# Two transformer layers on eight cores: value product and output's transposes moved behind the scores, and another PSUM bank for the second parity's output

### What does this kernel compute?

```python
x = L0_attn_x                                   # (16, 512, 128)
h = _layernorm(x) * (1 + ca) + sa
x = x + ga * attention_with_memory(h)           # 16 heads, segments of 64: first stage
h = _layernorm(x) * (1 + cb) + sb               # the layers work on h
for l in range(2):                              # 8 heads of 64, window 64
    h1 = shift_token(h)
    q, k, v = split(h1 @ wqkv[l], 3)
    q = l2norm(q) * qs[l]; k = l2norm(k) * ksc[l]
    q, k = rotary_xpos(q, k)
    sim = einsum('bhwid,bhwjd->bhwij', 8 * q, look_around(k))      # own block and the one before
    o = einsum('bhwij,bhwjd->bhwid', softmax(where(mask, -big, sim)), look_around(v))
    h = h + o @ wo[l]
    h2 = _layernorm(shift_token(h)) * lg[l] + lb[l]
    a, g = split(h2 @ w1[l] + b1[l], 2)
    h = h + (a * gelu(g)) @ w2[l] + b2[l]
out = x + gb * h
```

### What does the change do?

The value projection of tile i+1 is issued behind the scores of tile i, where that of tile i stood ahead of the transposes of queries and keys; the first one stands ahead of the loop. The transposes of the output of tile i-1 go from in front of those transposes to behind the value projection. The output of the odd heads is written to bank 0 (with keys and values) where it shared bank 3 with that of the even heads. On ScalarE the copy of the transposed keys comes first, then the copies of the next values and of the transposed output, then the exponentials. The five strings of turns are new from near their beginning, so the first stage is interleaved differently as well; they are cut below.

```diff
--- before.py
+++ after.py
@@ -159,12 +159,13 @@
 def f_order():
     out = []
     for l in range(DEPTH):
-        out += ([("q", l, 0), ("k", l, 0)] if l else []) + [("q", l, 1)]
+        out += ([("q", l, 0), ("k", l, 0)] if l else []) + [("v", l, 0), ("q", l, 1)]
         for i in range(NT):
-            out += [("v", l, i)] + ([("k", l, i + 1)] if i + 1 < NT else []) + ([("OT", l, i - 1)] if i else [])
-            out += [("qkT", l, i, 0), ("qkT", l, i, 1), ("S", l, i, 0), ("S", l, i, 1)]
+            out += ([("k", l, i + 1)] if i + 1 < NT else [])
+            out += [("qkT", l, i, 0), ("qkT", l, i, 1)]
+            out += [("S", l, i, 0), ("S", l, i, 1)] + ([("v", l, i + 1)] if i + 1 < NT else [])
             out += [("fT",)] if l + i == 0 else []
-            out += [("q", l, i + 2)] if i + 2 < NT else []
+            out += ([("OT", l, i - 1)] if i else []) + ([("q", l, i + 2)] if i + 2 < NT else [])
             for par in range(2):
                 out += [("PT", l, i, par), ("O", l, i, par)]
         out += [("OT", l, NT - 1)]
@@ -188,7 +189,9 @@
         return 1 + t[1]
     if kind == "w2":
         return 2 + t[1]
-    return {"q": 3, "fT": 3, "OT": 3, "O": 3, "wo": 1, "ln": 2, "lnT": 1}[kind]
+    if kind == "O":
+        return 0 if t[2] else 3
+    return {"q": 3, "fT": 3, "OT": 3, "wo": 1, "ln": 2, "lnT": 1}[kind]
 
 
 ROW_BANKS = 4
@@ -200,27 +203,27 @@
...
 SP_TURNS = (
-    "110010111122033021300100120101202010310313100222313002021321133301010011001101010011")
+    "001101001002210013301023010012231110230120122130110303223121133300101101001011100101")
 PE_TURNS = (
-    "0000000001111100111100101001011011001010000110101111010001001111011000010000010011101111010000100101"
...
+    "0000000001111100011110100100111000101100000101110000100111011000101001000010101000100001101111011010"
...
 def adaln_block(nc, x, wq, wk, wv, wout, beta_rows, beta_cols, wqkv, qsc, ksc, wo, lng, lnb, w1, b1, w2, b2, c, wmod,
@@ -977,17 +980,19 @@
                     if l:
                         yield from f_project(b, "q", l, 0)
                         yield from f_project(b, "k", l, 0)
+                    yield from f_project(b, "v", l, 0)
                     yield from f_project(b, "q", l, 1)
                     for i in range(NT):
-                        yield from f_project(b, "v", l, i)
                         if i + 1 < NT:
                             yield from f_project(b, "k", l, i + 1)
+                        yield from f_turn(b, l, i)
+                        yield from f_scores(b, l, i)
+                        if i + 1 < NT:
+                            yield from f_project(b, "v", l, i + 1)
+                        if l + i == 0:
+                            yield from f_modulate(b)
                         if i:
                             yield from f_rows(b, l, i - 1)
-                        yield from f_turn(b, l, i)
-                        yield from f_scores(b, l, i)
-                        if l + i == 0:
-                            yield from f_modulate(b)
                         if i + 2 < NT:
                             yield from f_project(b, "q", l, i + 2)
                         for par in range(2):
@@ -1669,11 +1674,13 @@
 
                 yield from inverse_root(b, 2)
                 for l in range(DEPTH):
+                    yield from f_values(b, l, 0)
                     for i in range(NT):
-                        yield from f_values(b, l, i)
+                        yield from f_turn(b, l, i)
+                        if i + 1 < NT:
+                            yield from f_values(b, l, i + 1)
                         if i:
                             yield from f_rows(b, l, i - 1)
-                        yield from f_turn(b, l, i)
                         yield from f_exp(b, l, i, 0)
                         yield from f_exp(b, l, i, 1)
                         yield from f_open(b, l, i)
```

More of the change, by code:

```diff
@@ L202 @@
 SP_TURNS = (
-    "110010111122033021300100120101202010310313100222313002021321133301010011001101010011")
+    "001101001002210013301023010012231110230120122130110303223121133300101101001011100101")
 PE_TURNS = (
-    "0000000001111100111100101001011011001010000110101111010001001111011000010000010011101111010000100101"
-    "1101011010100010000010010011110001000101111110010001000110111100101101110100101100110010010101100100"
-    "1000011101101001000110110011011011000100110010101111010001011011111011011010010001010001011100110101"
@@ L208 @@
-    "0011001000100101001101010110110101110010101011001100111100010101100110111010101111010001000011110111"
-    "0111")
-DVE_TURNS = (
[L211 to L215, removed]
+    "0000000001111100011110100100111000101100000101110000100111011000101001000010101000100001101111011010"
@@ new lines @@
+    "0000100100011001110101100100010101111110101001110100110011110001101011001101011011001110001010110110"
+    "1010001011100101000110101101010011010101010100100111010010010110111110010011001010101010111011101001"
+    "1000110100010010101100101110101010101101010110101101001110001011011101001001011101101000010011111100"
+    "1101")
+DVE_TURNS = (
+    "2222233002023322211321200332222300300003213312233223010210201211100000023230032232111313200344442201"
+    "0111112002023430044101334234231100113555020522303005011511115335200305003001001221133301112100002030"
+    "1111100300131102113021110010123010100011123102300100111301100100110300100301100001110110101010000110"
+    "1110101110011112211112112112102330003200300001302311120100311201110310000312110131210101100301301011"
+    "00101100101110011001100101111000000010111011110110110100101101")
@@ L216 @@
 ACT_TURNS = (
[L217 to L220, removed]
+    "2222222223332323223333002202323030222211132222101323333320033202032032222213222201213213030113030033"
@@ L221 @@
+    "2230232022332233224413211203412211033013010333303223235523120235203311001110020323330223133120001111"
+    "1303230312210012300101232213030110031010103033100011101100111100101221122112012223033302013003213302"
+    "21130012100301332111232011000303311011011001001101110011001011")
 POOL_TURNS = (
-    "3322223300221132663062602361326661632203023236210244102322323244031032552331323225050012323322230310"
-    "110123223323230011133333112222200002222200313333012121222333331101030232323322110103333311")
+    "2233223200223011230663232361602612306362632626310222044223214034321233223201553330015053133233222201"
@@ L226, in adaln_block @@
+    "110023222332330110133333112222200020222233333100111032333322221101033333202222110133333011")
 def adaln_block(nc, x, wq, wk, wv, wout, beta_rows, beta_cols, wqkv, qsc, ksc, wo, lng, lnb, w1, b1, w2, b2, c, wmod,
```

### What did one profiled run look like?

How to read it: one execution, slowest core, us unless ns; L and a number is a source line. 1 busy time by engine, 2 the same in 40 slices (tenths; PEclk the granted TensorE clock), 3 DMA queues, 4 the chain that set the end, 5 groups by cost and what they waited for, 6 DMA issues and landing times.

```text
span 409.2 us, 12827 instructions; the slowest of 8 cores (402.8 to 409.2 us)
## 1 busy us (share of the span) xinstructions
PE 336.3 (82%) x5256; PEld 234.0 (57%) x5256; DVE 263.4 (64%) x576; ACT 222.5 (54%) x465; POOL 159.3 (39%) x200
## 2 busy tenths in 40 slices
PE   2895997796699998878969888695998797796985
PEld 1585776575588866736546565442444555664443
DVE  3449468342844789797895764648487765746465
ACT  1384674583356685445576774433654775743240
POOL 0000331604544467777557823002458578220000
PEclk9998899898899999899999999899899998989899
DMA  5956356565124053110102010000102020100001
GB/s 143 218 169 168 94 152 162 144 204 150 33 61 136 8 162 85 28 28 2 33 22 54 4 41 0 15 0 0 28 0 54 2 54 0 41 15 2 0 0 51
DMA packets 33272, 26.22 MB, mean 64 GB/s; under 512 B 21184, under 2 KB 28736, under 8 KB 33088
## 3 DMA queue, kind: packets, MB, share of 16 engines
q1 hardware_dynamic: 33216, 25.42, 23.9%
HBM read 16.44 MB, written 5.24 MB: 53 GB/s over the span
## 4 chain that ended last, share of the span: by engine, by line
PE 50%; ACT 11%; DVE 11%; issue 10%; DMA 10%; SPq 4%; POOL 3%; DVEq 0%; POOLq 0%; ACTq 0%
ACT rowmem L1477 9%; PE banks L816 5%; PE banks L908 5%; PE banks L870 4%; PE banks L614 4%; PE banks L761 4%; PE banks L888 4%; PE banks L858 3%; DMA rowmem<-in_beta_rows 2%; PE banks L826 2%; PE banks L846 2%; PE banks L627 2%; DMA gz_d<-rowmem 2%; PE banks L751 2%; PE banks L918 2%
## 5 line engine op out<-in xcount | busy, mean ns | idle before, releaser
L1477 ACT ACTIVATE rowmem<-banks 128x512 f32<-128x512 f32 x194 | 117.8, 636 | 111.6 <-PE banks L816 37.9
L1477 ACT ACTIVATE rowmem<-banks,nb,rs 128x128 f32<-128x128 f32 x128 | 47.3, 481 | 11.1 <-DVE nb L1259 11.1
L816 PE MATMUL banks<-WQKV,rowmem 128*128 128x512 f32 x88 | 47.3, 632 | 4.8 <-ACT rowmem L1477 1.6
L1777 POOL TENSOR_TENSOR rowmem<-rowmem,ROT 128x1024 f32<-128x1024 f32 x16 | 37.7, 2356 | 7.6 <-DVE rowmem L1237 7.6
L1477 ACT ACTIVATE rowmem<-rowmem 128x512 f32<-128x512 f32 x61 | 37.0, 626 | 4.3 <-DVE rowmem L1111 2.1
L1726 POOL TENSOR_TENSOR rowmem<-rowmem,KEEP 128x512 f32<-128x512 f32 x16 | 21.1, 1331 | 43.7 <-DVE KEEP L1402 39.6
L614 PEld LDWEIGHTS banks<-rowmem,early 128*64 128x64 f32 x1024 | 33.4, 145 | 5.5 <-issue 5.1
L614 PE MATMUL banks<-rowmem,early 128*64 128x64 f32 x1024 | 36.1, 231 | 0.6 <-issue 0.6
L1746 POOL TENSOR_TENSOR rowmem<-rowmem 128x512 f32<-128x512 f32 x14 | 18.2, 1301 | 33.9 <-DVE rowmem L1136 33.8
L858 PE MATMUL banks<-ID,rowmem 128*128 128x128 f32 x128 | 21.9, 299 | 11.4 <-ACT rowmem L1477 11.3
L870 PEld LDWEIGHTS banks<-rowmem 128*64 128x64 f32 x512 | 19.3, 149 | 20.9 <-DVE rowmem L1265 8.7
(11 more groups left out here) (135 smaller groups left out, 646.2 us busy)
## 6 DMA issues: line engine op xcount, KB each, us to landing
v_d<-rowmem SPq DMA_DIRECT2D x8, 512.0 KB, 3.7
rowmem<-v_d SPq DMA_DIRECT2D x32, 128.0 KB, 3.4
rowmem<-rowmem SPq DMA_DIRECT2D x28, 130.0 KB, 2.3
rowmem<-gz_d SPq DMA_DIRECT2D x28, 128.0 KB, 3.3
WQKV<-in_wqkv SPq DMA_DIRECT2D x2, 768.0 KB, 5.5
early<-in_wout SPq DMA_DIRECT2D x2, 512.0 KB, 10.3
ROT<-in_rot_d SPq DMA_DIRECT2D x2, 512.0 KB, 6.9
W<-in_w SPq DMA_DIRECT2D x1, 682.0 KB, 7.1
```

What stands on the lines that cost most here:

```text
L816: mm(tile[:, :], RS[b][:, t * P:(t + 1) * P], WQKV[:, l, w * INNER:(w + 1) * INNER], start=True, stop=True).then_inc(f_ready[b], 1)
L1477: return nc.scalar.activation(o, i, func, **kw)
L1777: g_.tensor_tensor(kab[b], kh[b].unsqueeze(1).broadcast_to([P, 2, LH, DH]), ROT[:, l, 2:4, t, :].unsqueeze(2).broadcast_to([P, 2, LH, DH]) ...
```

### How long did it take before?

| what | value |
|---|---|
| median of 3 runs | 411.37 us (410.62 to 412.85) |
| profiled execution | 411.08 us, span of its slowest core 409.2 us |
| spans of the 8 cores | 402.8 to 409.2 us |
| TensorE (PE) busy | 336.3 us, 82% |
| weight load (PEld) busy | 234.0 us, 57% |
| VectorE (DVE) busy | 263.4 us, 64% |
| ScalarE (ACT) busy | 222.5 us, 54% |
| GpSimd (POOL) busy | 159.3 us, 39% |
| granted clock of the core shown | 0.953 of full speed |
| chain that ended last | PE 50%, ACT 11%, DVE 11%, issue 10%, DMA 10% |

### What did the forecast say?

TensorE was taken to bound the two layers' tile loops, with 21 us idle to win from. 5 us filled plus 1 us for the bank less 2 us for late keys and copies gave 411.4 - 4 = about 407.4 us, range 400 to 416.

### What happened to the run time?

The edit cost 3.1% of the run time.

The change made the kernel slower: 424.23 us (median of 4 runs, 423.58 to 424.89) against 412.11 us (4 runs, 410.62 to 415.71), a ratio of 1.0307 with a 95% interval of 1.0263 to 1.035. The profiled execution took 423.66 us; its 8 cores span 415.4 to 421.9 us, 419.2 in the mean, against 406.4 in the mean before.

A forecast was written before the change was run, and what follows sets the result against it.

The forecast's parts named there:

- TensorE bounds the tile loops, and what can be won is idle time: Two layers' tile loops, some 65 us each: TensorE bounds them, and its 21 us idle is all a better order can win.
- Half of the 10.5 us that the probabilities' transposes wait is filled: Probabilities' transposes wait 10.5 us in 11 waits for the exponentials; moved TensorE work fills half, 5 us won.
- The other bank is worth 1 us: Second parity's output in bank 0 no longer waits for the first's to be read; perhaps 1 us won in all.
- The copies in front of the exponentials are mostly free: ScalarE's two copies of some 0.6 us each go where it waits 9.2 us for row maxima; most is free.
- The new strings of turns count as nothing in the first stage, 3 us either way: First stage: its interleaving strings also change, counted as nothing, with 3 us either way.
- Late keys and late copies take back 2 us: Tile loops: value projection waits in bank 0 until the next keys are scaled; late keys and late copies cost 2 us.
- the sum: Whole kernel: 5 us filled plus 1 us for the bank, less 2 us for late keys and copies: 4 us less.
- the hole: TensorE's idle between scores and probabilities' transposes; some 1.5 us of work per tile and row moves in, 5 us filled.
- The range's upper end: Value projection waits some 0.5 us more in each of 16 tiles; 8 us lost against 3 won gives 416 us.

### Why was the prediction wrong?

Forecast were 407.4 us (400 to 416), measured 424.23, 12.1 us slower than before and above the range.

**The main cause** is the new interleaving, the five new strings of turns that came with the moves. Of the 12.8 us by which the mean of the 8 cores grew, 3.8 stand in the first stage, 7.1 in the first layer's stretch and 2.1 in the second's, and the waits found there stand also in a kernel that has turns of the new kind with the old order of steps (466.1 us in all, as each order needs turns of its own):

- 3.8 us in the first stage, which none of the moves touches (192.3 to 196.1 us). Over nine profiled runs the stage took 191.4 us with the old turns and 194.4 with the new ones, whatever the order in the layers.
- Up to 4.0 us in the first layer's stretch, by a wait of VectorE for GpSimd. In the new turns a small add of VectorE meets two groups of GpSimd instructions back to back; it took 5.37 us on core 7, and the like on five of 8 cores. With the add written as a reduce, which leaves out the 1e-5 added to the variance, its longest was 0.158 us on any core, and the stretch took 71.7 us instead of 75.7 in the mean. By the cores of one and the same execution it is less, 2.9 us: 77.4 us on the five cores with the wait, 72.8 on the three without. With the old order and turns of the new kind the add took 5.35 to 5.37 us on all 8 cores; in the kernel before it stayed at 1.9 us or less, and at 3.0 with the new turns in the first stage alone. The slowest core of the profiled execution had no such wait; there the last stretch took 3.5 us more at a granted clock of 0.80.
- 3.1 us more in the first layer's stretch and 2.1 us in the second's; TensorE's idle time rose by 3.6 and 1.9 us there (14.4 against 10.8, 20.2 against 18.3). Two waits are larger than that, and others shrank: in the first layer's the scores wait 4.7 us for copies of queries and keys where they waited 0.7, in the second's the transposes of the normalized tokens wait 4.9 us where they waited 2.1. With the old order and turns of the new kind these are 5.6 and 4.9 us, with the new order and nearly the old turns 1.3 and 0.6 us. That places these waits with the turns; what the kernel would gain without them was not measured.

What the moves cost or win by themselves was not parted from the turns that they need. They do need others: with the two rows interleaved nearly as before the change, the value projection behind the scores waited 31.5 us on the core read for the scaled keys that hold its bank, and the kernel took 520.0 us. In the changed kernel that wait is 1.8 us. Whether other turns would serve the moves better wasn't tried. On the changed kernel with the reduce, putting back the old bank, or putting the output's transposes as a filler in front of the scores, left as much idle time or more; so did the value copy behind the exponentials together with the output's transposes in their old place.

Point by point:

- *TensorE bounds the tile loops, and what can be won is idle time.* Right for the loops: in the layers 7.6 of the 9.2 us lost are idle time, the rest matmuls that took longer. Wrong was to look at these loops alone.
- *Half of the 10.5 us that the probabilities' transposes wait is filled.* Right: over both layers' stretches this wait fell from 11.3 to 6.5 us in the mean of 8 cores.
- *The other bank is worth 1 us.* Right in kind, too small: with the old bank alone put back, idle time rose by 1.0 and 2.8 us.
- *The copies in front of the exponentials are mostly free.* Nothing speaks against it. The exponentials do start later, in the tile read 5.4 us after the scores' end instead of 1.05, but with the value copy behind them it was still 5.1 us: they wait for the row maxima, to which VectorE comes late.
- *The new strings of turns count as nothing in the first stage, 3 us either way.* This step failed: they cost 3.8 us, or 3.1 by the larger set. In the layers the prediction gave the new strings no term at all, and that is the larger failure: a wait of VectorE for GpSimd, up to 4.0 us, and the two longer waits of TensorE. The trace of before had a small form of the first: the same add took 1.50 us on core 7.
- *Late keys and late copies take back 2 us.* This step failed in size. Without the wait for GpSimd the layers' stretches were still 5.2 us longer, where the sum had 4 us less, although the hole was filled by about what was forecast and the bank won more. The mechanism that it priced, the value projection waiting for scaled keys in the shared bank, is real, 31.5 us with nearly the old turns, but only 1.8 us of it are left with the turns that came with it. The range's upper end, 0.5 us more of this wait in each of 16 tiles, named the right direction by a mechanism that did not carry the loss.

### What carries over to other kernels?

A change of order and a change of interleaving are two changes. Give each a term of its own in the sum, and run each order under the other's interleaving: a wait that stands there under both orders does not need the moved steps. The times of such mixed kernels say little, 466.1 and 520.0 us here, but the places of their waits say much. Before a step is moved ahead, read what its buffer's last reader waits for, since on in-order queues that reader's whole chain comes ahead with it. Judge a new layout stretch by stretch, idle time beside length, also where nothing was meant to change.

### What did the runs show of the hardware?

An add of VectorE on 128x2 numbers, SBUF to SBUF, took 5.37 us while GpSimd worked on SBUF tensors, and ended with it (204.20 against 204.18 us); as a reduce on the same numbers it took 136 to 158 ns on every core of the two kernels read, also where it began 0.3 us into the same GpSimd instruction as the add had. The Trainium skill, SBUF — State Buffer, section Who interferes with whom, has this as an exclusive lock on a port pair that VectorE and GpSimd share, which `tensor_scalar` can take and `tensor_reduce` on trn2 never does. The trace agrees with both halves: the add ended with GpSimd's work, and the reduce, put in its place in the same kernel, never took over 0.158 us. By the profile the add began at 198.83 us, before GpSimd's first group (199.40), and ended only with the second.

TensorE's mean granted clock in the first layer's stretch fell from 0.984 to 0.932 with the change and was 0.961 without the 5.37 us wait, on another chip, and of the 4.0 us by which the stretch shortened about half came as shorter matmuls (busy 59.2 to 57.3 us). The clock did not go by idle time alone: with the value copy behind the exponentials and the output's transposes back in their place the stretch had 16.1 us idle, more than the 14.4, at a clock of 0.980.
